# Last chunk normed and gated group by group, token ranks summed by the matmul engine, sigmoid's table loaded ahead

**Profile.** One profiled execution on the slowest core, in us unless ns is written; L12 is line 12 of the kernel. 1 busy time (PEld: TensorE's weight loads), 2 busy tenths in 40 slices (PEclk: granted clock), 3 DMA queues, 4 the chain that ended last, 5 costly groups with the idle time before them and its releaser, 6 DMA issues.

```text
span 557.9 us, 11843 instructions
## 1 busy us (share of the span) xinstructions
PE 443.6 (80%) x3332; PEld 232.1 (42%) x3333; DVE 355.8 (64%) x1211; ACT 356.7 (64%) x506; POOL 184.3 (33%) x239
## 2 busy tenths in 40 slices
PE   4523796999999998999888999989999218999950
PEld 1422333324434433443543344433332107988840
DVE  7583464576676866766778586670350663899990
ACT  4200652876887777787677778879988007877740
POOL 3010421101453333064334207432415030254554
PEclk9766778999999999999999999999999657999985
DMA  3003111430121113022111301211101733343321
GB/s 121 19 0 106 64 63 64 144 92 32 63 92 66 61 54 106 20 78 93 65 60 38 100 33 67 70 62 60 48 1 39 227 115 87 94 110 101 108 62 33
DMA packets 28238, 40.72 MB, mean 73 GB/s; under 512 B 3192, under 2 KB 15648, under 8 KB 28192
## 3 DMA queue, kind: packets, MB, share of 16 engines
q1 hardware_dynamic: 24128, 32.03, 18.4%
q0 software_dynamic: 2816, 6.89, 3.5%
q10 hardware_dynamic: 1248, 1.27, 0.7%
HBM read 24.60 MB, written 15.57 MB: 72 GB/s over the span
## 4 chain that ended last, share of the span: by engine, by line
PE 46%; DVE 19%; ACT 12%; issue 11%; DMA 6%; POOL 2%; SPq 2%; ACTq 1%; POOLq 0%; DVEq 0%
PE outputs L1261 13%; ACT probs L687 11%; PE scores L1242 11%; PE scores L1315 6%; PE outputs L1324 3%; PE misc L1194 3%; DMA kT<-k_spill 2%; PE misc L1212 2%; PE misc L1174 2%; PE misc L1182 2%; PE misc L1165 2%; DMA k_spill<-k_parts 2%; DVE rot_b L902 1%; PE misc L1183 1%; POOL out L652 1%
## 5 line engine op out<-in xcount | busy, mean ns | idle before, releaser
L687 ACT ACTIVATE probs<-scores 128x1024 f32<-128x1024 f32 (+1 forms) x320 | 278.6, 940 | 91.9 <-PE scores L1242 90.5
L1261 PE MATMUL outputs<-probs,v_pad 128*32 128x512 f32 (+3 forms) x1536 | 160.5, 506 | 6.9 <-POOL probs L614 4.9
L614 POOL TENSOR_SCALAR_AFFINE_SELECT probs<-probs 128x512 f32<-128x512 f32 x128 | 83.7, 666 | 227.9 <-ACT probs L687 227.9
L1242 PE MATMUL scores<-qT,kT 64*128 64x512 f32 (+3 forms) x768 | 136.5, 414 | 28.2 <-ACT probs L687 15.5
L1242 PEld LDWEIGHTS scores<-qT,kT 64*128 64x128 f32 x768 | 64.8, 189 | 136.7 <-ACT probs L687 106.2
L991 DVE STREAM_TRANSPOSE oT<-outputs 128x512 f32<-128x512 f32 x32 | 22.6, 707 | 58.6 <-PE outputs L1261 58.6
L652 POOL DMA_INDIRECT out<-oT,number_out x40 | 38.6, 966 | 56.3 <-DVE oT L1108 47.2
L1261 PEld LDWEIGHTS outputs<-probs,v_pad 128*32 128x32 f32 x1536 | 34.0, 110 | 51.1 <-issue 27.7
L734 ACT ACTIVATE resid<-probs 128x516 f32 x42 | 26.6, 634 | 33.2 <-DVE tile_expert L1048 20.5
L1315 PE MATMUL scores<-oT,resid 128*128 128x128 f32 x320 | 45.6, 288 | 0.9 <-issue 0.6
L1315 PEld LDWEIGHTS scores<-oT,resid 128*128 128x128 f32 x320 | 40.9, 200 | 2.7 <-DVE oT L1055 1.2
(11 more groups left out here) (191 smaller groups left out, 538.0 us busy)
## 6 DMA issues: line engine op xcount, KB each, us to landing
qT<-q_spill SPq DMA_DIRECT2D x128, 64.0 KB
stage<-xs_rows SPq DMA_DIRECT2D x42, 130.0 KB, 2.1
q_spill<-q_parts SPq DMA_DIRECT2D x16, 256.0 KB, 2.9
kT<-k_spill SPq DMA_DIRECT2D x64, 64.0 KB
probs<-in_W1b SPq DMA_DIRECT2D x1, 2064.0 KB, 7.9
stage<-in_uT SPq DMA_DIRECT2D x8, 256.0 KB, 5.1
k_spill<-k_parts SPq DMA_DIRECT2D x32, 64.0 KB
xs_rows<-zero_rows SPq DMA_DIRECT2D x1, 1300.0 KB, 12.7
```

The source lines that it names most:

```text
L614: nc.gpsimd.affine_select(out=pr, in_=pr, pattern=[[0, GH], [1, P]], compare_op=ALU.is_ge, fill=0.0, base=0, channel_multiplier=-1).then_i ...
L687: nc.scalar.activation(dst, S2[n % 2][:, :, 0:w], ACT.Exp, scale=float(HD) ** -0.5).then_inc(scores_read, 1)
L1242: ins = mm(S2[n % 2][:, m, at:at + w], kT[rows, g, P * i:P * i + P], qT[rows, pair, g, CH * (c + 1) - w:CH * (c + 1)], start=True, stop=Tr ...
L1261: ins = mm(O[unit["out"] % 2][32 * j:32 * j + 32, CH - w:CH], v_pad[:, i, g, :], probs[:, u % PROBS, j, at:at + w], start=unit["first"], s ...
```

**Starting point.**

| | before |
|---|---|
| PE busy | 443.6 us (80%), 3332 instructions |
| DVE busy | 355.8 us (64%), 1211 instructions |
| ACT busy | 356.7 us (64%), 506 instructions |
| ACT `probs` (L687), busy and idle just before | 278.6 us, 91.9 us, of which 90.5 us until PE `scores` (L1242) |
| last chunk in the chain of waits: `r_den`, `o_n`, `gate`, tanh, `og`, `ogT` | 0.56, 0.69, 0.61, 0.64, 0.70, 0.72 us |
| last chunk: `onehot`, then `rank` on PE (L1219, L1220), then `slot_f` start | 447.00, 448.26 and 448.70, 449.36 us |
| first expert tile's sigmoid: table load, first use | 464.88 us for 1.28 us, 466.18 us |

**Reference program.**

```python
x = layernorm(x + state_space(x))                  # x: (4, 1024, 128) float32
# attention in 32 blocks of 128 tokens: 16 heads of 8, 4 key/value groups
attn = softmax(where(causal, q @ k.T / sqrt(8), -inf))
o = attn @ v
o = o * sigmoid(o @ Wg + bg)
x2 = x + o @ Wo + bo
h2 = rmsnorm(x2)
expert = argmax(h2 @ Wr + br)                      # one of 8 experts for each token
u = h2 @ W1[expert] + b1[expert]
y = (u[:256] * sigmoid(u[256:])) @ W2[expert] + b2[expert]
x = layernorm(x + x2 + y)
```

**Modification.** The `norm` and `gate` of the last chunk are done for groups 0 to 2 ahead of the transpose of group 3's outputs, and for group 3 behind it. In every chunk the running counts over the tiles leave DVE: `seen` is now one row of counts of the earlier chunks, and PE adds three more matmuls with `onehot` to the rank; DVE brings `seen` up to date after the slots are written. ScalarE calls sigmoid once on a spare element after the last tanh.

```diff
-        seen = sb("seen", [P, TQ + 1, E])
+        seen = sb("seen", [P, E])
+        chosen = sb("chosen", [P, E])
...
-            for run, name in EPI:
-                piece("after", B, run, name)
+            for n, groups in enumerate((slice(0, NKV - 1), slice(NKV - 1, NKV))):
+                act.wait_ge(gate_ready, B * NC + n)
+                g = gate[:, :, groups, :]
+                nc.scalar.activation(g, g, ACT.Tanh).then_inc(gate_tanh, 1)
+            nc.scalar.activation(hs_tmp[:, 0:1], no_tokens[:, 0:1], ACT.Sigmoid)
...
                     v.tensor_copy(slot[:], slot_s[:]).then_inc(slot_ready, 1)
+                    link(v.tensor_reduce(chosen[:], onehot[:].rearrange("p q e -> p e q"), AX_X, ALU.add))
+                    v.tensor_tensor(seen[:], seen[:], chosen[:], ALU.add).then_inc(seen_ready, 1)
+
+            def last_norm(groups, done):
+
+                span = slice(CH * (NC - 1), CH * NC)
+                turned_o = oT[:, groups, span].rearrange("p g (n x) -> p g n x", x=BLK)
+                n = groups.stop - groups.start
+                by_group = lambda ap: ap[:, :, groups, :].rearrange("p n g d -> p g n d")
+                dve.wait_ge(o_read, B * NO - NKV + groups.stop + 2)
+                link(v.reciprocal(r_den[:, groups], turned_o[:, :, :, VG]))
+                rd = r_den[:, groups].unsqueeze(3).to_broadcast([P, n, NB, HD])
+                v.tensor_tensor(by_group(gate), turned_o[:, :, :, HD:VG], rd, ALU.mult).then_inc(gate_ready, 1)
+                link(v.tensor_tensor(by_group(o_n), turned_o[:, :, :, 0:HD], rd, ALU.mult))
+                dve.wait_ge(gate_tanh, B * NC - 1 + done)
+                og_rows = og[:].rearrange("p q (n g d) -> p (q n) g d", g=NKV, d=HD)[:, :, groups, :]
+                link(v.scalar_tensor_tensor(og_rows, gate[:, :, groups, :], 1.0, o_n[:, :, groups, :], ALU.add, ALU.mult))
+                if groups.stop == NKV:
+                    v.transpose(ogT[:], og[:].rearrange("p q d -> p (q d)")).then_inc(og_ready, 1)
...
-                link(v.tensor_tensor(onehot[:], lg[:], top, ALU.is_equal))
-
-                for q in range(TQ + 1):
-                    ins = v.tensor_tensor(seen[:, q, :], seen[:, (q - 1) % (TQ + 1), :],
-                                          onehot[:, q - 1, :] if q else no_tokens[:], ALU.add)
-                    if q < TQ:
-                        link(ins)
-                ins.then_inc(route_ready, 1)
+                v.tensor_tensor(onehot[:], lg[:], top, ALU.is_equal).then_inc(route_ready, 1)
...
+            last_norm(slice(0, NKV - 1), 1)
             keep_outputs(B - 1, NU - 1)
+            last_norm(slice(NKV - 1, NKV), 2)
             for run, name in EPI:
-                piece("after", B, run, name)
+                if name not in ("norm", "gate"):
+                    piece("after", B, run, name)
...
                     mm(rank, before[:], onehot[:].rearrange("p q e -> p (q e)"), start=True, stop=False)
-                    mm(rank, ones_sq[:], seen[:, 0:TQ, :].rearrange("p q e -> p (q e)"), start=False, stop=True).then_inc(full, 1)
+                    pe.wait_ge(seen_ready, cc)
+                    mm(rank, ones_sq[:], seen[:].unsqueeze(1).to_broadcast([P, TQ, E]), start=False, stop=False)
+                    for q in range(1, TQ):
+                        ins = mm(rank[:, E * q:], ones_sq[:], onehot[:, 0:TQ - q, :].rearrange("p q e -> p (q e)"), start=False, stop=q == TQ - 1)
+                    ins.then_inc(full, 1)
...
-            mm(PY[1][:, 0:E], ones_sq[:], seen[:, TQ, :], start=True, stop=True).then_inc(count_ready, 1)
+            pe.wait_ge(seen_ready, B * NC)
+            mm(PY[1][:, 0:E], ones_sq[:], seen[:], start=True, stop=True).then_inc(count_ready, 1)
```

More of the change, by code:

```diff
@@ L394, in block_kernel @@
         slot_ready = sem("slot_ready")
+        seen_ready = sem("seen_ready")
         scattered = sem("scattered")
@@ L1349, in _ @@
                 down(k, k % RING)
-DVE_STEPS = 112
+DVE_STEPS = 104
 NORM_OPS = 14
```

**Estimate beforehand.** PE, just ahead of ACT, was taken to set the attention's pace, with a serial DVE chain behind it. 560.7 + 5.2 (attention) - 2.2 (tail) = 563.7 us, range 560.0 to 566.5 us.

**Outcome.** Run time went up by 0.58%.

The changed kernel took 564.04 us (median of 20 runs, 562.64 to 565.14) against 561.65 us for the kernel before beside it (20 runs, 558.28 to 566.35): a ratio of 1.0058, 95% interval 1.0042 to 1.0075. It is slower by a little over half a per cent. The ratio and its interval come from the fast runs; they are not the quotient of the two medians, which is 1.0043. The profiled executions have spans of 561.0 and 557.9 us.

A forecast was written before the change was run, and what follows sets the result against it.

The forecast's parts named there:

- three more matmuls at each of seven ranks: In the attention: about 0.84 us more per rank in PE's chain, +5.9 us in all, some 5.2 us staying.
- the parts behind the attention: Behind the attention, where the chain is serial on DVE: the change gives back 2.2 us.
- the two opposing parts: Extra matmuls in the attention cost 5.2 us; the tail behind it gives back 2.2 us.
- The price of one matmul: At a rank on PE: 0.28 us for one matmul, and the narrower ones should not be cheaper.
- DVE sets nothing: In the attention: DVE is relieved of three small operations per chunk, but this gains nothing as DVE sets nothing.
- The split norm and gate: Last chunk: o_n leaves the chain; reciprocal, gate, tanh and og shrink by about 0.35 us each, 2.1 us in all.
- The step of the rank from `onehot` to the slots: Behind the attention: five additions, about 1.0 us, leave; three matmuls at 0.35 to 0.4 us each enter; no gain.
- The sigmoid's table: Behind the attention: its load disappears from the chain, but PE has its own work there, so about 0.3 us gained.
- The term for the later count: Behind the slots: the count for the fills comes later, which may eat a few tenths of a us.
- The other side: In the attention: ACT catches up and hides the extra matmuls; only the tail's 2.2 us and table load count: 558.0 us.

The follow-up runs named there:

- second profile of the kernel before: The kernel before, profiled and timed again with nothing edited: 560.41 us, ratio 0.9988 (0.9952 to 1.0023).

**Why the prediction was right, and where its terms were off.**

**The main cause: three matmuls per rank in PE's path.** The prediction said that PE is ahead of ACT in the attention, so that three more matmuls at each of seven ranks reach the end, as +5.2 us. They do. From the start of a rank to the next scores PE takes 1.22 us instead of 0.56 us, and ACT waits for the scores 4.5 us longer. With three idle matmuls of the same shape put into the kernel before at the seven ranks, and nothing else, it took 567.31 us against 562.14 us, a ratio of 1.0082 (1.0051 to 1.0114). With the new rank alone the ratio was 1.0052 (1.0024 to 1.0081), with the parts behind the attention alone 0.9962 (0.9924 to 0.9999). The forecast of the whole was 563.7 us, +3.0 us on the 560.7 us of three runs. Measured were 564.04 us against 561.65 us, +2.4 us by the medians and a ratio of 1.0058 (1.0042 to 1.0075). The direction and the two opposing parts were right; that 563.7 us met 564.04 us so closely owes something to the kernel before, whose own median had moved by 0.9 us.

**The price of one matmul was mis-sized.** It was put at 0.28 us, by dividing the rank's 0.56 us by its two matmuls. The added ones cost 0.22 us each, 0.66 us a rank and 4.62 us for seven, not 5.9 us: the old block also holds the step to the next kind of matmul. That the narrower ones would not be cheaper was right: a matmul of 32 columns took 0.22 us too, from 142.63 to 142.85 us. The Trainium skill, "TensorE: Matmul & The Clock Gate", section "LDWEIGHTS (loading the stationary operand)", puts a weight load at the number of its columns divided by 1.2, in ns, which gives an estimate of 107 ns for 128 columns. The six instructions of 0.66 us come to 110 ns each, which agrees; that the weight loads set the pace was not tested by itself.

**"DVE sets nothing" was wrong.** The prediction said that DVE gets less work at each chunk in the attention, but that nothing there waits for it. PE waited twice for DVE's transpose of `oT` in the first profile of the kernel before, 0.56 and 1.17 us, and a third time, 0.56 us, in its second. With the counts moved to PE the long wait went, and that interval between ranks got 0.70 us shorter although the rank grew by 0.66 us: 1.36 us back. The first wait is absorbed even when DVE keeps its work and PE only comes later, as with the idle matmuls. Together the two took 2.0 us off the 4.62 us, where the prediction had allowed 0.7 us (5.9 less 5.2).

**A stall that was not foreseen put it back.** Near 265 us DVE's multiplication `o_n` now starts 0.08 us behind POOL's mask and not 0.07 us ahead. It takes 1.10 us instead of 0.69 us, ACT waits 0.56 us longer for DVE before the tanh, and PE idles 1.26 us instead of 0.22 us. Then PE's granted clock falls to 0.50 (1.2 GHz) for some 3 us: 2.05 us in all. The Trainium skill, "SBUF — State Buffer", section "Who interferes with whom", says that VectorE and GpSimd share one pair of ports, that a VectorE instruction with two inputs in SBUF contends for it with a GpSimd instruction that reads SBUF, and that it is locked, not divided; who comes first keeps it. The trace agrees with that order of events: POOL's two masks took 2.15 us where `o_n` came first and 1.68 us where the mask did. All five profiles with the extra matmuls have `o_n` behind the mask (by 0.02 to 0.29 us, at 0.89 to 1.16 us), the wait of 1.26 us and the low clock; both profiles of the kernel before have none of them. So the late tanh comes with the order of the two engines. What brings the clock down is open: the kernel with only the parts behind the attention changed lost 2.81 us to a low clock at the same place, with `o_n` ahead of the mask at 0.69 us and PE's waits no longer than in the kernel before.

**The closeness in the attention was luck.** The +4.98 us of the first two profiles are 4.62 us of matmuls, less 2.0 us of waits for `oT`, plus 2.05 us of the stall and 0.3 us of POOL's masks. The forecast had 1.3 us too much for the matmuls and 1.3 us too little for what is absorbed; with both put right it would have been 2.6 us instead of 5.2 us. It was met because 2.35 us came on top that it did not know of. Against the second profile of the kernel before the difference is 4.4 us.

**The parts behind the attention gave 1.4 us, not 2.2 us.** The split norm and gate were put at 2.1 us and gave 1.88 us. Their early `og` over groups 0 to 2 runs beside POOL's last two masks, which took 1.54 us instead of 1.22 us, and PE waited 1.89 us for them instead of 1.57 us: 0.3 us back, counted above in the attention. The step of the rank from `onehot` to the slots gained 0.29 us where none was expected: three matmuls for five additions cost 0.23 us net, but the multiplication by `onehot`, 0.72 us beside a POOL addition before, now takes 0.20 us without one. From `ogT` to `onehot` another 0.30 us went, as it also did with the new rank alone and with the new norm, gate and sigmoid alone; why is open. The sigmoid's table was put at 0.3 us: the stretch of the tiles lasts 97.50 to 97.99 us in four profiles with it loaded early and 97.91 to 98.23 us in four without, 0.3 us apart on average. The Trainium skill, "ScalarE: Activation LUTs", section "What ACT_TABLE_LOAD costs", gives about 1283 ns for the load, and the trace has 1.28 us; it was mostly under PE's own work. These gains are 2.8 us.

**The term for the later count was mis-sized most.** "A few tenths" were allowed for it; the way from the slots to the first tile's load grew by 1.40 us and took half of the 2.8 us. The zero fills behind the experts' regions wait for the count of tokens, the count for `seen`, and `seen` now stands behind the slots, so the fills and not the scatter ended last. With the count taken while PE works on the rank the scatter ended last again, the load came 0.7 us earlier against the slots, and the kernel took 562.91 us, a ratio of 1.0014 (0.9992 to 1.0036). The other 0.7 us are the scatter's own transfer, which took 3.95 us in that run and 3.25 us in the kernel before; in the kernel with the idle matmuls, with nothing changed behind the attention, it took 3.69 us, and why it varies is open.

**The other side.** It was said that ACT might catch up and hide the matmuls, giving 558.0 us. It did not: where PE had no wait for `oT` to lose, an interval between ranks grew by 0.64 to 0.66 us, the full price. Each short wait for `oT` hid 0.6 us of the 4.62 us. The 558.0 us was also added up wrongly: 560.7 us less the 2.2 us of the parts behind the attention is 558.5 us, and the table load was already in the 2.2 us.

**What to carry to other kernels.**

Small operations that leave a half-idle engine for the one in front are not free because they are narrow: here a matmul of 8 to 24 columns cost 0.22 us in PE's path, seven times three of them 4.6 us, against 1.4 us that the parts behind the attention gave. Those parts without the new rank made the kernel faster than before, 561.0 us against 562.14 us. Price such a move from the gap between starts of neighbours in the timeline, at each place where it runs, and look also at what is put behind it: a sum that moved 0.4 us of work behind the slots became the new end of the chain through the fills. Then look for waits on the engine that is relieved: one of 1.17 us went with its work.

**What the runs showed of the hardware that was not expected.**

- The order of two engines turned on a shift of 0.15 us. DVE's `o_n` took 0.69 us in the three profiles where it started ahead of POOL's mask and 0.89 to 1.16 us in the five where it started behind it; in those five PE then paused for 1.26 us instead of 0.22 us, and 2.0 to 2.1 us were lost, the low clock behind it counted in.
- The same attention code ran one interval between ranks in 46.39, 46.34 and 49.20 us in three profiles, the last with PE's clock at 0.50 to 0.66 from 268 to 276 us. Ahead of it, from 262 to 268 us, PE was busy for 4.79 us in that profile and for 4.31 us in the kernel before, where the clock stayed whole.
- The times of the kernels with the old rank on DVE scatter widely (558.28 to 566.35 us for the kernel before beside the changed one), those with the new rank less (562.64 to 565.14 us for the changed one, 563.85 to 567.41 us with the new rank alone). Of 35 runs of the kernel before, those from 566.65 to 567.26 us had a mean granted clock of 0.901 to 0.907, the ten shortest (558.91 to 560.97 us) 0.910 to 0.915. That drops of the clock are the reason was not shown.
